# Dummy matmuls at the start of a one-core decoder kernel: fewer of them, and placed behind the waits for a PSUM bank

**Profile.** One profiled execution on the slowest core, in us unless ns is written; L12 is line 12 of the kernel. 1 busy time (PEld: TensorE's weight loads), 2 busy tenths in 40 slices (PEclk: granted clock), 3 DMA queues, 4 the chain that ended last, 5 costly groups with the idle time before them and its releaser, 6 DMA issues. The chain is left out here.

```text
span 743.8 us, 31374 instructions
## 1 busy us (share of the span) xinstructions
PE 712.9 (96%) x11721; PEld 593.0 (80%) x11721; DVE 541.3 (73%) x1406; ACT 533.9 (72%) x1943; POOL 531.4 (71%) x875
## 2 busy tenths in 40 slices
PE   8889999999999999999999999999999998799994
PEld 6568888888888888888888888888888887666563
DVE  3567787787778777777777788887877776555763
ACT  2577777778777777777788887877778777544452
POOL 4476767877777777777788877777777777546565
PEclk9999999999999999999999999999999999889998
DMA  6000001211101000000000000000010000141240
GB/s 243 12 10 10 10 10 56 64 37 38 29 29 34 7 18 26 25 25 25 26 25 25 24 26 25 24 25 26 24 33 10 11 9 10 54 129 44 79 126 20
DMA packets 22802, 27.61 MB, mean 37 GB/s; under 512 B 3448, under 2 KB 18684, under 8 KB 22656
## 3 DMA queue, kind: packets, MB, share of 16 engines
q1 hardware_dynamic: 19152, 17.80, 8.0%
q0 software_dynamic: 2784, 6.56, 2.4%
q10 hardware_dynamic: 720, 1.26, 0.5%
HBM read 16.82 MB, written 9.24 MB: 35 GB/s over the span
## 5 line engine op out<-in xcount | busy, mean ns | idle before, releaser
L1127 ACT ACTIVATE PX<-P,mx 128x128 f32<-128x128 f32 x512 | 186.7, 417 | 11.2 <-DVE mx L708 11.0
L1410 POOL TENSOR_TENSOR PX<-PX,mx 128x512 f32<-128x512 f32 x128 | 130.8, 1042 | 13.3 <-DVE mx L713 13.1
L1127 ACT ACTIVATION_READ_ACCUMULATOR PX<-P,mx 128x1 f32 x512 | 131.4, 257 | 0.0
L647 DVE TENSOR_REDUCE nmf<-P 128x4 f32<-128x512 f32 x128 | 79.5, 683 | 16.1 <-PE P L227 16.1
L708 DVE TENSOR_REDUCE mx<-P 128x4 f32<-128x512 f32 x128 | 82.9, 669 | 3.3 <-PE P L327 3.3
L1136 ACT ACTIVATE PT<-P 128x512 f32<-128x512 f32 x128 | 69.8, 599 | 20.2 <-PE P L340 20.2
L1405 POOL TENSOR_TENSOR rq<-rq,tq 128x1024 f32<-128x1024 f32 x32 | 76.0, 2374 | 2.9 <-DVE tq L672 2.9
L1400 POOL TENSOR_TENSOR rk<-rk,tk 128x1024 f32<-128x1024 f32 x32 | 76.1, 2377 | 0.0
L292 PE MATMUL P<-wvT,cxT 128*128 128x512 f32 x128 | 70.0, 629 | 1.1 <-DMA wvT<-in_wvT 0.7
L1370 POOL CAST nm<-nmf 128x16 bf16<-128x16 f32 x32 | 6.4, 201 | 88.7 <-DVE nmf L647 88.7
L1091 ACT ACTIVATE PS<-P 128x512 f32<-128x512 f32 x128 | 66.6, 614 | 2.6 <-PE P L248 2.6
(11 more groups left out here) (179 smaller groups left out, 1834.7 us busy)
## 6 DMA issues: line engine op xcount, KB each, us to landing
ew<-in_ew SPq DMA_DIRECT2D x9, 384.0 KB, 3.4
xrow<-z_xs SPq DMA_DIRECT2D x24, 136.0 KB, 2.1
z_xs<-c SPq DMA_DIRECT2D x16, 136.0 KB, 3.0
x<-in_x SPq DMA_DIRECT2D x32, 64.0 KB, 1.9
cxT<-in_ctxT SPq DMA_DIRECT2D x31, 64.0 KB, 1.8
wk<-z_xs SPq DMA_DIRECT2D x6, 136.0 KB
wvT<-z_xs SPq DMA_DIRECT2D x6, 136.0 KB, 2.0
tab<-in_tab SPq DMA_DIRECT2D x1, 512.0 KB, 7.5
```

Of the source, the lines that this page charges most:

```text
L647: dve.tensor_reduce(nmf[b % 2][:, 0, r, :], v3(bank(f"s{r}")), AX.X, ALU.max, negate=True).then_inc(S["v_bm"][r], 1)
L1127: t = act.activation(PX[(4 * b + r) % 6][:, c, :], p[:, c * 128:c * 128 + 128], ACT.Exp, bias=m[:, 0, r, c:c + 1], scale=1.0, accum_out=m[ ...
L1410: pool.tensor_tensor(X[:, :, :], X[:, :, :], mx[b % 3][:, 2, r, :].rearrange("p (h a) -> p h a", a=1).to_broadcast([128, 4, 128]), ALU.mul ...
```

**Timings so far.**

| what | value |
|---|---|
| median of 3 runs | 745.86 us (744.95 to 746.98) |
| the profiled execution | 745.86 us, span 743.8 us |
| PE busy | 712.9 us, 96% of the span |
| VectorE (DVE), ScalarE (ACT), GpSimd (POOL) busy | 541.3, 533.9, 531.4 us |
| PE busy from 16 to 20 us | 2.35 of 4 us |
| PE busy from 28 to 32 us | 3.11 of 4 us |
| PE busy from 32 to 36 us | 4.00 of 4 us |

**Reference program.**

```python
x = x + _L0_attn_ref(_layernorm(x), w_in, b_in, w_out, b_out)        # itself returns x + out
x = x + _L0_xattn_ref(_layernorm(x), ctx_1024, ctx_1024, wq, wk, wv, wo)
x = x + _L0_ffn_ref(_layernorm(x), up, gate, down, router, w_up_s, w_gate_s, w_down_s)
# self-attention: softmax(q k^T / sqrt(8)) v, all 128 keys; then the output projection
# cross-attention: q = x wq^T, k, v = ctx wk^T, ctx wv^T, rotary embedding on q and k,
#   keys j with i - 32 <= j <= i, softmax, times v, times wo^T
# feed-forward: the expert with the largest router logit, silu(x gate^T) * (x up^T) down^T,
#   plus the shared expert
```

**Patch.** The three calls of `nothing` (49, 20 and 38 dummies) are gone, and with them the helper. In its place `take` itself issues dummies, into the bank that it has just waited for and before the stage's own waits for its inputs: 36 when slot `a` of batch 0 is taken, 23 when slot `kE` of batch 0 is taken. The stages and their order stay.

```diff
+WARM = {('a', 0): 36, ('kE', 0): 23}
...
                 for sem, value in held.get(BANK[slot], ()):
                     pe.wait_ge(sem, value)
                 held[BANK[slot]] = until
-                return P[:, BANK[slot], :]
-
-            def nothing(count):
-                p = P[:, BANK["qO"], :]
-                for _ in range(count):
+                p = P[:, BANK[slot], :]
+                for _ in range(WARM.get((slot, b), 0)):
                     pe.matmul(p[:, 128:256], ones[:, :], ones[:, :], start=True, stop=True, skip_group_check=True)
+                return p
...
-            nothing(49)
             first(a_tr, 0)
             first(a_qkv, 0)
-            nothing(20)
             first(a_tr, 1)
             first(c_v, 0, 0)
             first(b_s, 0)
-            nothing(38)
             first(r_k, 0, 0)
             first(b_nm, 0)
             first(b_st, 0)
```

**Forecast.** TensorE was taken to set the pace behind the prologue, busy 96% of the span. Delays of 1.1, 3 or 5 us, by when the clock rises, were weighed as 2.6 us: 745.9 + 2.6 = 748.5 us, range 745.5 to 751.5.

**Effect.** Change in run time: +0.69%.

| kernel | median | range | runs |
|---|---|---|---|
| before | 744.8 us | 741.33 to 746.98 | 9 |
| after | 749.5 us | 745.64 to 751.69 | 9 |

The ratio after to before is 1.0069 (95% interval 1.0050 to 1.0089): slower by 0.69%, or 5.1 us of 744.8 (the medians differ by 4.7 us). The profiled execution of after took 752.78 us (span 750.7 us), which is more than any of the nine, so the delays read from its profile are larger than the usual ones; that of before took 745.86 us.

The account below looks back on a forecast made before the run.

Parts of the forecast that it names:

- loss of clock: At the kernel's start: with fewer first dummies PE idles from 4.9 to 6.2 us and misses the rise to the upper level.
- most of it carried to the end: From the start to the kernel's end: most of the 1.1, 3 or 5 us delay stays in the total time.
- the first lot as the cause: First dummies, 36 for 49: they end at 4.9 us, PE idles until 6.2, so the clock's rise is probably missed.
- the rise missed more often than not: After the 36 first dummies: the clock's rise from 1.2 GHz fails to come in more than half the executions.
- the lot of 20 and the 38 as idle filling: Second and third lots at the start: they ran while PE waited anyway, so dropping 20 and 15 dummies gains nothing.
- The moved dummies at the upper level: Behind the bank wait, before the first keys' matmuls: 23 dummies at 0.056 us each take 1.3 us.
- the transpose 1.1 us late: First batch's transpose of the maxima: cannot start before 17.1 us instead of 16.02, a delay of 1.1 us.
- Values and scores doubled on the chain: First values (1.10 us) and scores of about that length: double at the lower level, about 2 us.
- a late rise: Clock at the start: it rises only later than in the scores, so the sum of delays is 5 us.
- the place: The 23 dummies behind the bank wait, ahead of the maxima's transpose: they delay it by 1.1 us.
- dummies and keys: The 23 dummies and first keys: if the level is still low at 14.6 us, they cost 2.5 us more.
- no loss of clock: Clock at the start: it rises early, as before, so the sum of delays is only 1.1 us.

**Why the prediction was right in direction, near in size and wrong in its cause.**

The forecast was 748.5 us, 745.5 to 751.5, slower with a chance of 0.52. Measured were 749.5 us against 744.8 (ratio 1.0069, 1.0050 to 1.0089). The forecast added 2.6 us to 745.9 us, and the rise was 4.7 to 5.1 us, nearly twice that. The 748.5 us come so near to the 749.5 partly because the first three runs of the kernel before, on which the forecast stood, lay 1.1 us above the nine. That is luck, and so in part is the direction, as the loss of clock that it expected came about in another way.

**The main cause.** The change takes away the dummies that kept TensorE's clock up in the waits of the start: both the lot of 20 behind the first projections and the 38 right behind the first scores. PE then works at the lower level (1.2 GHz) through values, scores, the moved dummies and part or all of the keys, and this stretch lies on the chain that fills the pipeline. Adding 38 dummies ahead of the bank wait to the changed kernel, with nothing taken out, brought its ratio from 1.0069 to 1.0027, about 3.1 us of the 5.1; in the traces the 23 moved dummies then held PE for 1.28 us instead of 2.43, and the keys took 1.11 us instead of 2.02. Taking the 23 dummies behind the wait out of that kernel too brought 1.0006, another 1.6 us by the middle values, with intervals (1.0004 to 1.0050 and 0.9983 to 1.0030) that allow none.

**Where the delay goes.** The forecast had most of it carried to the end, and that was right. In the trace of the changed kernel the maxima's transpose of the first batch is 6.0 us late (21.99 for 16.02 us), the second batch's scores 8.5 us, the last batch's row transpose, near 595 us, 9.9 us, of which 1.1 us came in between 68 and 88 us of its trace, in this execution alone. The forecast read PE as busy nine tenths or more from the fourth slice on; in the tail of the page (8799994) it is not, and there the two profiled executions differ by 3 us for a reason of their own. In the six experiments the lateness at the last batch is within 0.3 us of that at the transpose, but for the kernel with 38 dummies added, where a second fall made 2.9 us into 3.8.

**The step that failed: the first lot as the cause.** The forecast held the cut from 49 to 36 responsible, as PE then idles from 4.9 to 6.2 us and might miss the rise. With that cut alone the kernel took 744.21 us against 744.07 (ratio 0.9990, 0.9968 to 1.0012), and with the cut undone alone it still took 748.1 us (1.0058). What the first lot adds on top of the other two parts is not resolved. Nor do the traces show the rise missed more often than not: in the one execution profiled of each kernel, the first projections ran at the upper level in two of the four with 36 dummies, and in all four with 49. Where it was missed, it did cost: the transpose of the changed kernel stands at 21.99 us, and at 20.00 with the 49 restored. The Trainium skill, "TensorE: Matmul & The Clock Gate", Part 1, says that the activity monitor runs freely and isn't reset at a kernel's start, so that the point of the change varies from run to run. These traces agree: the same 36 dummies stand ahead of fast projections (0.49 us) twice and of slow ones (0.79 us) twice.

**The second step that failed: the lot of 20 and the 38 as idle filling.** The forecast said that they ran while PE waited anyway, so nothing is gained, and it had no term for what they do to the clock: it reckoned with a rise that is missed, not with a fall after a rise. It is true that they did not delay the chain. But without the 20, with 49 at the start, the level was up in the first projections and down again by 9.9 us at the latest, and values and scores took 2.05 and 2.09 us instead of 1.10 and 1.14. Left out alone, the 20 cost 1.1 us by the medians (745.18 against 744.06; ratio 1.0014, 0.9993 to 1.0035, so a loss is not shown by the times) and put the transpose 2.0 us late, and no more, because the level rose during the 38 dummies. With the third lot moved alone the kernel took 744.87 us (1.0013) and the transpose was 1.1 us late. Both together, with 49 at the start, took 748.1 us (1.0058): more than the sum of 0.14% and 0.13%, though with three intervals of 0.2% to either side the times do not prove that excess. At the transpose it is 2.0 + 1.1 against 4.0 us; the 0.9 us more fit the 23 dummies, which at the lower level take 2.43 us instead of 1.29 (1.1 us).

**Terms that were right.** The moved dummies at the upper level: 1.3 us forecast, 1.28 and 1.29 us in two traces; the transpose 1.1 us late, forecast, and 1.07 us in the trace where only this lot was moved. Values and scores doubled on the chain, about 2 us: their reductions ended 1.7 us late in the trace with 49 and no 20.

**The size.** The forecast's own terms for a late rise (1.1 for the place, 2 for values and scores, 2.5 for dummies and keys) add up to 5.6 us, and it wrote 5. Place, dummies and keys together were thus put at 3.6 us. In the trace with 49 and no 20 they made 2.3 us, as the level rose within the keys ((20.00 - 16.27) - (16.02 - 14.57), from the last reduction to the transpose); in the profiled execution of the changed kernel they made 2.9 us, and the low level went on to 29 us and cost 2.5 us more up to the second scores, which the forecast did not have. The 2.6 us of the forecast lie between no loss of clock (1.1 us) and a late rise (5 us). The former was given too much weight: with neither the 20 nor the 38, the traced executions show 4.0 and 6.0 us at the transpose, and the medians 4.0 and 4.7 us.

**What stays open.** With only the first lot cut, the trace is 2.0 us late up to the last batch, and 12 timed runs show no loss; how often its clock is low at the start is not known. The changed kernel with only the 20 put back (36, 20, 23 behind) was not run, so the share of the 20 in it is seen in the traces and not measured in time. Nor is it settled how much of the remaining scatter of each kernel, about 4 to 9 us between its fastest and slowest run, comes from the start and how much from the tail, where pairs of the same kind of expert matmuls took 0.96 us in one place and 2.07 us in another.

**What to carry to other kernels.**

Leaving PE idle in the waits of the start is not free: dummies that end inside a wait cost nothing on the chain, and they can decide how fast the real work behind it runs. So judge them by the durations of that work and not by their own time. Put them ahead of the wait that they are to fill; behind it they are on the chain, and on a low clock they cost twice (2.43 us instead of 1.29). Ahead of it, leave room for the lower level: 38 dummies that took 2.29 us in the kernel before took 3.34 us in one that reached them on a low clock, and ended 0.6 us after the reductions that they were to wait out. Lots that keep the clock up back each other, so test them together as well as one by one: each of the three parts alone moved the time by 0.14% or less here, within the noise, and the whole cost 0.69%.

**What the runs showed of the hardware.**

- The length of an idle time alone did not tell whether the level fell. After the 20 dummies and the first scores it held through 2.61 us of idling (the next dummies 56 ns each). After the first projections alone it had fallen once PE had idled for 1.38 us (kernel with 49 and no 20).
- The level can rise when the work has already stopped. In two traces the 36 first dummies ran at the lower level throughout (4.02 us, ending at 5.1 us), PE idled for 1.23 us, and the next transpose took 0.30 us, as at the upper level; in two others with the same 36 it took 0.45 us.
- The printed clock can miss the low level at the start. In the changed kernel's trace it is 1.00 for all of the first 36 us, though matmuls take nearly twice their time up to 29 us. In the trace of the kernel with 49 at the start, no 20 and the 23 behind the wait, where the level had been up before, it prints 0.50 from 12 to 16 us. The durations are the surer sign:

```profile
12.00:16.00 4.00, 3.14 (x10) 1.00 0.69 271
16.00:20.00 4.00, 2.25 (x22) 1.00 0.01 3
```

  These are stretches of the changed kernel, in which the scores take 2.09 us instead of 1.14.
- Back-to-back 128x128 bf16 matmuls stood 106 ns apart at the lower level (2.43 us for 23) and 56 ns at the upper (1.28 us for 23). The Trainium skill, "TensorE: Matmul & The Clock Gate", Part 1, gives 106.7 and 55.6 ns for this size, and the traces agree.
